# Key features on four row groups of 32, and the values masked by ScalarE

## What was changed

The contraction of the features is split into four groups of 32 rows instead of two of 64, each with 128 of the 512 feature columns and a bank of its own; both tiles and both halves of a round now lie side by side in a bank. TensorE signals once per round and waits once per round. ScalarE reads the values out of bank 3 with the mask as its scale, one operation per tile, before the features of the round; VectorE no longer does it. The key sums read the new layout.

```diff
+RG = P // QUAD
-        feat_sum = w_all[0:KP, 0:2, :]
+        feat_sum = w_all[0:KP, 0:2, :].rearrange("p a (b n) -> p (a b) n", b=2)
-        feat = sb("feat", [KP, 2, 2, 2, FG])
+        feat = sb("feat", [KP, 2, RG, 4 * P])
...
+                else:
+                    pe.wait_ge(feat_act, Z + 2 * KT * b + 4 * u - 2)
                 for x in range(2):
                     t = 2 * u + x
-                    if u > 0:
-                        pe.wait_ge(feat_act, Z + 2 * KT * b + 4 * u + 2 * x - 4)
                     for g in range(2):
+                        at = slice((2 * x + g) * P, (2 * x + g + 1) * P)
                         for y, (k, wt) in enumerate(split(k_parts, wf_parts)):
-                            for h in range(2):
-                                r = slice(h * SP, (h + 1) * SP)
-                                ins = pe.matmul(ps[0:KP, bank_of(u, 2 * x + h), g * FH:(g + 1) * FH],
-                                                k[r, g, t * KP:(t + 1) * KP], wt[r, h * FH:(h + 1) * FH],
+                            for r in range(RG):
+                                rows = slice(r * QUAD, (r + 1) * QUAD)
+                                ins = pe.matmul(ps[0:KP, bank_of(u, r), at],
+                                                k[rows, g, t * KP:(t + 1) * KP], wt[rows, r * P:(r + 1) * P],
                                                 start=(y == 0), stop=(y == 2))
-                    ins.then_inc(feat_mm, 1)
+                ins.then_inc(feat_mm, 2)
...
# ScalarE, each round
                     act.wait_ge(sum_mm, Z + (ROUNDS + 1) * b + u - 1)
+                    act.wait_ge(v_mm, Z + ROUNDS * b + u + 1)
+                    for x in range(2):
+                        ins = act.activation(v_now[:, u % 2, x, :, :].rearrange("p h e -> p (h e)"),
+                                             ps[0:KP, 3, x * D:(x + 1) * D], ACT.Identity,
+                                             scale=mask2[:, b, 2 * u + x:2 * u + x + 1])
+                    ins.then_inc(v_sb, 1)
                     act.wait_ge(key_summed, Z + KT * b + 2 * (u - 1))
-                    for x in range(2):
-                        act.wait_ge(feat_mm, Z + KT * b + 2 * u + x + 1)
-                        for h in range(2):
-                            act.activation(feat[:, u % 2, x, h, :], ps[0:KP, bank_of(u, 2 * x + h), :], ACT.Relu) \
-                                .then_inc(feat_act, 1)
+                    act.wait_ge(feat_mm, Z + KT * b + 2 * u + 2)
+                    for r in range(RG):
+                        act.activation(feat[:, u % 2, r, :], ps[0:KP, bank_of(u, r), :], ACT.Relu) \
+                            .then_inc(feat_act, 1)
...
# VectorE, each round
-                    dve.wait_ge(v_mm, Z + ROUNDS * b + u + 1)
-                    dve.wait_ge(sum_mm, Z + (ROUNDS + 1) * b + u - 1)
-                    dve.tensor_tensor(v_now[:, u % 2, :, :, :],
-                                      ps[0:KP, 3, :].rearrange("p (x h e) -> p x h e", x=2, h=HP),
-                                      mask_now[:, t:t + 2].unsqueeze(2).unsqueeze(3)
-                                      .to_broadcast([KP, 2, HP, VW]), ALU.mult).then_inc(v_sb, 1)
                     for x in range(2):
-                        dve.wait_ge(feat_act, Z + 2 * KT * b + 4 * u + 2 * x + 2)
+                        dve.wait_ge(feat_act, Z + 2 * KT * b + 4 * u + 4)
```

More of the change, by code:

```diff
@@ L925 @@
 FG = 512
-FH = FG // 2
 F32R = mybir.dt.float32r
@@ L1136, in quad_of @@
                 return ps[r:r + VW, 7, at + p // 4 * P:at + (p // 4 + 1) * P]
-            def columns_of(p):
-                return p // 4 * FH + p % 2 * P
             def add_sums(b, u):
@@ L1149, in add_sums @@
                     for p in range(HP):
-                        at = columns_of(p)
+                        at = (2 * x + p // 4) * P
                         ins = pe.matmul(quad_of(p, 0), v_now[:, u % 2, x, p, :],
-                                        feat[:, u % 2, x, p % 4 // 2, at:at + P],
+                                        feat[:, u % 2, p % 4, at:at + P],
                                         start=(u == 0 and x == 0 and p < 4), stop=False, skip_group_check=True)
@@ L1159, in key_sums @@
                 for p in range(HP):
-                    at = columns_of(p)
+                    at = p // 4 * P
                     r = (p % 4) * QUAD
                     ins = pe.matmul(ps[r:r + 1, 7, 2 * P + p // 4 * P:2 * P + (p // 4 + 1) * P], ones[:, :],
-                                    feat_sum[:, p % 4 // 2, at:at + P],
+                                    feat_sum[:, p % 4, at:at + P],
                                     start=False, stop=False, skip_group_check=True)
@@ L1200, in _ @@
         def _(act):
-            for s in (exped, turned_sb, k_hi_ready, feat_act, sum_sb):
+            for s in (exped, turned_sb, k_hi_ready, v_sb, feat_act, sum_sb):
                 act.sem_inc(s, Z)
@@ L1260, in _ @@
             link = InOrder(dve, core.dve_step, dve0)
-            for s in (maxed, mask_read, added, k_lo_ready, v_sb, key_summed, sum_kept):
+            for s in (maxed, mask_read, added, k_lo_ready, key_summed, sum_kept):
                 dve.sem_inc(s, Z)
@@ L1330, in sequence @@
             def sequence(b, each_tile=None):
-                dve.wait_ge(v_sb, Z + ROUNDS * b)
                 dve.wait_ge(key_summed, Z + KT * b)
@@ L1361, in sequence @@
                             dve.wait_ge(w_lo_ready, len(weights))
-                            dve.tensor_scalar(feat_sum[:, :, :], feat[:, 0, 0, :, :], mask_now[:, 0:1], None,
+                            dve.tensor_scalar(feat_sum[:, :, :], feat[:, 0, :, 0:2 * P], mask_now[:, 0:1], None,
                                               ALU.mult).then_inc(key_summed, 1)
@@ L1365, in sequence @@
                             dve.wait_ge(key_summed, Z + KT * b + t + x)
-                            dve.scalar_tensor_tensor(feat_sum[:, :, :], feat[:, u % 2, x, :, :],
+                            dve.scalar_tensor_tensor(feat_sum[:, :, :], feat[:, u % 2, :, x * 2 * P:(x + 1) * 2 * P],
                                                      mask_now[:, t + x:t + x + 1], feat_sum[:, :, :],
```

## What the kernel has to compute

```python
# B = 8 sequences, Sk = 1500 keys, NH = 16 heads of HD = 16, FD = 64 features
k, v = heads(key, Wk, bk, Sk), heads(value, Wv, bv, Sk)
k_prime = jax.nn.relu(jnp.einsum('bhnd,fd->bhnf', k, Wkf))
k_prime = k_prime * attention_mask[:, None, :, None]
kv = jnp.einsum('bhnf,bhne->bhfe', k_prime, v)
k_sum = jnp.sum(k_prime, axis=2)
```

## Baseline

| what | value |
|---|---|
| median of 3 runs | 1579.59 us (1578.41 to 1580.48) |
| profiled execution: its own time, its span | 1587.02 us, 1585.7 us |
| busy over the span: PE, DVE, ACT | 1491.9 us (94%), 1042.1 us (66%), 722.3 us (46%) |
| busy from 240 to 320 us: PE, DVE, ACT | 79.50, 61.24, 41.30 us |
| granted clock of TensorE from 240 to 525 us | 1.00 of full speed |

### Its profile

How to read it: one execution, slowest core, us unless ns; L and a number is a source line. 1 busy time by engine, 2 the same in 40 slices (tenths; PEclk the granted TensorE clock), 3 DMA queues, 4 the chain that set the end, 5 groups by cost and what they waited for, 6 DMA issues and landing times.

```text
span 1585.7 us, 29010 instructions
## 1 busy us (share of the span) xinstructions
PE 1491.9 (94%) x11306; PEld 1271.3 (80%) x11306; DVE 1042.1 (66%) x1525; ACT 722.3 (46%) x1275; POOL 216.2 (14%) x218
## 2 busy tenths in 40 slices
PE   6997999999999799988899999999999999989998
PEld 3565677877878699766789899999999999888997
DVE  6685677789898766457775555555555554586665
ACT  2463354544454444331444444444444544454553
POOL 3430030005787000000000000000000000000000
PEclk9999999999999899999999999999999999998999
DMA  6213242121200233100411111111111120123331
GB/s 182 67 52 124 73 146 113 45 118 45 118 1 2 97 114 107 38 1 30 151 43 40 40 40 40 40 46 56 55 40 40 41 66 1 38 90 100 117 118 47
DMA packets 27784, 108.08 MB, mean 68 GB/s; under 512 B 5671, under 2 KB 7847, under 8 KB 23143
## 3 DMA queue, kind: packets, MB, share of 16 engines
q1 hardware_dynamic: 24068, 95.40, 17.8%
q0 software_dynamic: 2624, 7.77, 1.7%
q10 hardware_dynamic: 978, 3.31, 0.6%
HBM read 106.00 MB, written 0.46 MB: 67 GB/s over the span
## 4 chain that ended last, share of the span: by engine, by line
PE 76%; DVE 14%; ACT 4%; issue 3%; DMA 2%; POOL 0%; ACTq 0%; SPq 0%; DVEq 0%; POOLq 0%
PE psum L2039 14%; PE psum L2016 13%; PE psum L2496 10%; PE psum L2511 6%; PE psum L2055 4%; PE psum L1128 4%; PE psum L1110 3%; PE psum L1095 2%; DVE c_w_all L1366 2%; PE psum L1151 2%; PE psum L2104 1%; PE psum L2095 1%; PE psum L1079 1%; PE psum L2026 1%; DVE c_k_lo L1337 1%
## 5 line engine op out<-in xcount | busy, mean ns | idle before, releaser
L2039 PE MATMUL psum<-a_r_hi,a_p_store 125*128 125x256 f32 x1344 | 259.2, 278 | 1.4 <-issue 0.8
L2193 ACT CAST a_p_store<-psum 125x512 fp32r<-125x512 f32 x168 | 98.5, 586 | 284.9 <-PE psum L2055 284.9
L2039 PEld LDWEIGHTS psum<-a_r_hi,a_p_store 125*128 125x128 f32 x1344 | 215.5, 188 | 7.9 <-issue 1.0
L2327 DVE TENSOR_TENSOR a_p_store<-psum,a_p_store 125x512 fp32r<-125x512 f32 x168 | 116.2, 691 | 159.2 <-ACT a_p_store L2193 159.2
L2039 PE MATMUL psum<-a_r_lo,a_p_store 125*128 125x256 f32 x672 | 186.1, 277 | 0.0
L1229 ACT ACTIVATE c_feat<-psum 125x512 f32<-125x512 f32 x192 | 99.1, 604 | 97.6 <-PE psum L1128 95.4
L2039 PEld LDWEIGHTS psum<-a_r_lo,a_p_store 125*128 125x128 f32 x672 | 126.6, 188 | 6.3
L1366 DVE SCALAR_TENSOR_TENSOR c_w_all<-c_feat,c_mask_now,c_w_all 125x1024 f32<-125x1024 f32 x88 | 117.7, 1338 | 20.5 <-ACT c_feat L1229 17.4
L2016 PE MATMUL psum<-a_t_hi,a_q_hi 128*128 128x500 f32 x336 | 129.8, 441 | 0.1
L2305 DVE TENSOR_REDUCE a_neg_max<-psum 128x1 f32<-128x1500 f32 x56 | 96.3, 1720 | 23.3 <-DVE a_inv L2319 19.9
L2016 PE MATMUL psum<-a_t_lo,a_q_hi 128*128 128x500 f32 x336 | 103.5, 389 | 0.0
(11 more groups left out here) (351 smaller groups left out, 3630.4 us busy)
## 6 DMA issues: line engine op xcount, KB each, us to landing
m_w<-in_m_pack SPq DMA_DIRECT2D x64, 448.0 KB, 3.3
c_ctx_t<-in_ctx_t SPq DMA_DIRECT2D x8, 1500.0 KB, 6.6
c_ctx_r<-in_ctx_r SPq DMA_DIRECT2D x8, 1500.0 KB
a_raw<-in_ctx_t SPq DMA_DIRECT2D x8, 1500.0 KB
a_raw<-in_ctx_r SPq DMA_DIRECT2D x7, 1500.0 KB
a_w<-in_a_w SPq DMA_DIRECT2D x32, 256.0 KB, 2.7
w_o<-in_w_o SPq DMA_DIRECT2D x1, 2048.0 KB, 16.8
f_w<-in_f_w SPq DMA_DIRECT2D x2, 1024.0 KB, 5.8
```

What stands on the lines that cost most here:

```text
L2039: ins = pe.matmul(ps[:, 7, 0:D], p[:, t, :], v[:, t, :], start=(t == 0 and m == 0), stop=(t == KT - 1 and m == 2))
L2193: act.copy(p_hi[:, 4 * u:4 * u + 4, :].rearrange("p t n -> p (t n)"), ps[0:KP, 6, :]).then_inc(p_hi_ready, 1)
L2327: dve.tensor_tensor(p_lo[:, p4, :].rearrange("p t n -> p (t n)"), ps[0:KP, 6, :], p_hi[:, p4, :].rearrange("p t n -> p (t n)").bitcast(F32 ...
```

## A guess before measuring

The prediction took TensorE as the bound, its work filling the rounds almost without a gap. It summed 1579.6 - 5 (feature blocks) - 3 (VectorE) + 8 (sequence ends) to about 1580 us, 8 times in 10 between 1562 and 1598 us.

## Timing with the edit

Run time stayed within half a per cent, up by 0.44%.

| kernel | median (range, runs) | ratio to before, 95% interval |
|---|---|---|
| before | 1580.64 us (1577.67 to 1585.51, 14) | |
| after | 1587.91 us (1584.83 to 1591.61, 14) | 1.0044 (1.0032 to 1.0057) |

The change makes the kernel slower by 7.3 us between the medians, 0.44% by the ratio; the interval is 5 to 9 us, so this is clear of the noise. The profiled executions don't show that by their spans, 1585.7 us before and 1585.0 us after: up to the stage's first keys the one before took 184.6 us, the one after 178.5 us, and the change touches nothing there. (This is also why the profiled execution before is longer than the runs without a profile; the one after, 1586.29 us, lies among its runs.) So the traces are compared inside the stage, and totals are taken from the medians.

The account below looks back on a forecast made before the run.

Parts of the forecast that it names:

- the likeliest case: Whole kernel: about 1580 us, no measurable change; chances given were faster 0.38, the same 0.25, slower 0.37.
- the ends of the sequences: Sequence ends: the single signal starts the chain after the whole feature block and four evictions, costing 8 us.
- three ends at up to 1.8 us: Three sequence boundaries: the later chain through evictions, key sums and context split to the next keys loses up to 1.8 us.
- four or five at 0.8 us: Four or five other sequence boundaries: the later hand-over loses about 0.8 us.
- The feature block: TensorE's feature matmuls: groups of four take 0.11 to 0.13 us, saving 0.1 us per round, about 5 us over 48 rounds.
- VectorE's relief: VectorE in each round: losing a 682 ns operation, rarely what TensorE waits for, gains 2 to 4 us.
- The other side: Feature blocks: four row groups halve them, 0.7 us in each of 48 rounds, less VectorE's chain, giving 1555 us.
- take turns: Weight loads in the feature block: the four loads run in turn, 0.2 us or more a group, giving 1630 us.

## Review

### Why the range held and the likeliest case did not come

The forecast was 1580 us, no measurable change, within 1562 to 1598 us; measured were 1587.9 us, slower by 7.3 us. The range held it; the likeliest case did not come.

**The main cause.** TensorE hands the features over once per round, both tiles together, instead of once per tile. At the end of each sequence the evictions and the key sums of the last round start later, and the attention's product or the next keys wait for them. With row groups of 64 kept and the mask on ScalarE, that single signal alone took the kernel from 1580.1 to 1596.0 us, 15.9 us. The four row groups gave 8.1 us back (1596.0 to 1587.9 us), and the mask's move alone gave 0.5 us (1580.6 to 1580.1 us, not clear of noise). These three steps lead from the one kernel to the other, so they add up to the 7.3 us; by the length of the stage in single traces they are 12.8 us lost, 5.7 and 3.2 us gained. With the last of the six rounds alone made as before, signal per tile and all, the new kernel took 1582.8 instead of 1587.9 us.

**The step that failed: the ends of the sequences, put at 8 us.** The mechanism was the one forecast (a whole block instead of a half, four evictions instead of two), but the term was too small: it was 15.9 us by the medians, 12.8 us by the length of the stage in a pair of traces. Its own items, three ends at up to 1.8 us and four or five at 0.8 us, add up to as much as 9.4 us. Against the traces, item by item:

- The three ends that were given up to 1.8 us lost 1.7, 2.1 and 1.7 us, about as forecast in size, but not in place: 0.9 to 1.5 us up to the next keys, and 0.5 to 0.8 us more up to the first features. In the first and the last of them VectorE, late, makes the low parts of the keys late as well. In the middle one TensorE had been idle for 3.3 us and its granted clock then fell to half, where 1.8 us idle had left it at full speed; in a trace with the same wait and no slow clock the 0.7 us were not lost. The prediction had no such item.
- The four ends followed by the attention's product were given 0.8 us and lost 1.1 to 1.4 us, 4.6 us in all (4.54 instead of 3.45 us from the transposes to the product, in the first). They wait twice, for the evictions between the transposes and for the key sums.
- The end of the last sequence was given 0.8 us at most and lost 1.8 us. The first round of the first sequence lost 0.7 us and had no item.

That is 12.6 of the 12.8 us. The 3 us between the stage's length and the medians are not placed: the trace with the single signal is of the fastest of its kernel's four executions (1590.1 us against a median of 1596.0 us), and no run separates the rest from scatter.

**The feature block, put at 0.1 us less, 5 us in all.** It became 0.15 us shorter, 1.46 instead of 1.61 us, and gave 8.1 us in all by the medians (5.7 us by the traces of the stage). The reason held: a group of four matmuls with 128 moving columns is not half as long as a pair with 256, since every matmul still loads 125 stationary columns. Cutting the loads to 64 columns in nine of twelve groups, all else equal, brought the block to 1.02 us, 49 ns a group for 61 columns. The Trainium skill, page "TensorE: Matmul & The Clock Gate", section "LDWEIGHTS (loading the stationary operand)", states that a load's time goes with its columns (about columns / 1.2 in ns) and not with its rows. The traces agree on the rows and on the slope, with 182 ns for 125 columns in 64 rows, 184 ns in 32 rows, and 131 ns for 64 columns, 0.87 ns a column between the last two. They don't agree on the length: by the page's figure 125 columns would take 104 ns (an estimate), 80 ns less than measured. The page "TensorEngine Tiling (Array Packing)" of the Trainium skill, section "Key Properties", states that different tiles load and multiply in parallel; the trace agrees, since four loads of 184 ns pass in a group of at most 122 ns (1.46 us over twelve).

**VectorE's relief, put at 2 to 4 us.** By the medians it was 0.5 us (interval of the ratio 0.9983 to 1.001), by the two traces of the stage 3.2 us; TensorE had waited 4.8 us for the masked values. As an item of the sum it was about right by the traces, and too large by the medians. But its real weight was missed, because it was counted by itself: with the single signal and the mask still on VectorE the kernel takes 1610.7 us (row groups of 32) or 1614.0 us (of 64). There the mask stands in VectorE's order behind key sums that wait for all four evictions, and TensorE, which needs the last values read out of their bank, waits 22 to 23 us. Moving the mask saves 23 us in the new kernel and nothing measurable in the old one.

**Luck.** That the sum came within 8 us owes something to luck. The ends were put too low by 5 to 8 us, and the blocks, put at 5 us and worth 6 to 8 us, made up for a part of that. The 23 us that a single signal costs while VectorE masks the values stood in no item; the change avoided them because it moves the mask too. And the range of 36 us held all these outcomes except that one (1610.7 and 1614.0 us).

**The other side.** The way to a faster kernel, feature blocks of half the length, did not come, by the loads' columns. The loads did not take turns either: 48 matmuls passed in 1.46 us.

**What stays open.** In this pair of traces the stage explains 3.8 us of the 7.3 us; the two single traces are samples of times that scatter by 7 us, and the stretches outside the stage, untouched, differ between traces by as much as 6 us. And with the last round as before, the kernel still isn't faster than before (ratio 1.0 to 1.0032) although its blocks save 6 us; the stage in its trace is 2.8 us shorter, which the medians don't show. In the sequences where VectorE has extra work its chain ends last. That this extra work is the cause is read from the chain; no run took it away. In the trace of the kernel after, the clock fell to half at the end of the last sequence too, and the last products of the stage took about 0.7 us longer for it; whether that happens in every execution no run shows.

### What to carry to other kernels

When a faster layout makes two tiles share their banks, it also joins their hand-over; price the later hand-over at each place where the pipeline drains, the very first and last included, not in the steady rounds; follow it past the first wait to the next, and look at the granted clock behind every longer wait of TensorE. Before splitting matmuls finer to shorten them, compare the weight load's columns with the moving columns: once the load sets the pace, fewer moving columns give little (half as many took a block from 1.61 to 1.46 us here). An operation that frees a buffer for the bottleneck belongs on an engine where nothing slower stands ahead of it in program order; what moving it is worth depends on what it queues behind, so such edits can't be summed one by one.

### What the runs showed of the hardware that was not expected

Four row groups at once pass four loads in the time of less than one: 48 loads of 184 ns and 48 matmuls passed in 1.46 us, 30 ns per matmul, and 48 matmuls, 36 of them with narrower loads, in 1.02 us, 21 ns per matmul. So issuing was no limit at 30 ns; whether it is one at 21 ns no run shows.

Where a wait of TensorE grew from 1.8 to 3.3 us, a granted clock of 0.50 (1.2 GHz) instead of 1.00 (2.4 GHz) followed in four of five traces. In the kernel with mask and single signal eight key matmuls of 500 moving columns then came 0.42 us apart instead of 0.23 us. The same wait was once followed by full speed, so the wait alone does not decide it.
